# A change to an adapter, attention and expert layer on one core: first loads and adapter products regrouped, and the last rows' polynomials, weights and tiles reordered

**Trace summary.** The page is one execution under the profiler, slowest core; times in us unless marked ns, Lnnn a source line. Parts: engine busy times, 40 slices in busy tenths (PEclk is TensorE's granted clock), DMA queues, the critical chain, the costliest instruction groups (busy, mean ns, idle before and its releaser), DMA issues.

```text
span 741.4 us, 12203 instructions
## 1 busy us (share of the span) xinstructions
PE 712.9 (96%) x3669; PEld 600.8 (81%) x3669; DVE 418.9 (57%) x969; ACT 456.0 (62%) x1244; POOL 513.0 (69%) x489
## 2 busy tenths in 40 slices
PE   5999999999999999999999999999999898879998
PEld 4788888888888888888888888888878776657886
DVE  2643555555555555465555567677467654986333
ACT  4445665656766775666566767777576557546453
POOL 4568789768777987785469648876997778920630
PEclk9999999999999999999999999999999999789999
DMA  7624012102221322221001101121342331210001
GB/s 205 189 70 170 10 29 58 58 15 57 72 73 47 94 73 80 64 75 40 30 28 57 44 29 58 43 71 58 100 108 93 97 93 46 79 43 30 30 15 42
DMA packets 52944, 49.59 MB, mean 67 GB/s; under 512 B 4418, under 2 KB 39122, under 8 KB 52882
## 3 DMA queue, kind: packets, MB, share of 16 engines
q1 hardware_dynamic: 52162, 47.97, 22.0%
q10 hardware_dynamic: 432, 0.59, 0.3%
q0 software_dynamic: 288, 0.27, 0.1%
HBM read 46.72 MB, written 2.10 MB: 66 GB/s over the span
## 4 chain that ended last, share of the span: by engine, by line
PE 86%; DVE 5%; issue 2%; SPq 2%; ACT 2%; POOL 1%; DMA 1%; DVEq 0%; ACTq 0%
PE psum L1249 21%; PE psum L1250 21%; PE psum L1251 21%; PE psum L1375 7%; PE psum L1444 3%; PE psum L1445 3%; PE psum L1446 3%; PE psum L1361 2%; PE psum L1358 1%; PE psum L1472 1%; DMA angles<-c_sin 1%; POOL W_lo L1142 0%; SPq L472 0%; DVE late_prep L875 0%; DMA raw<-in_L_ffn_w 0%
## 5 line engine op out<-in xcount | busy, mean ns | idle before, releaser
L1142 POOL TENSOR_TENSOR W_lo<-raw,W_hi 128x512 fp32r<-128x512 f32 x132 | 171.8, 1323 | 15.0 <-ACT W_hi L570 15.0
L709 ACT ACTIVATE probs<-probs,neg_max 128x64 f32<-128x64 f32 (+1 forms) x256 | 93.0, 364 | 135.9 <-DVE neg_max L1032 135.9
L1223 POOL TENSOR_TENSOR probs<-probs,row_inv 128x128 f32<-128x128 f32 (+1 forms) x128 | 62.1, 506 | 122.7 <-DVE row_inv L861 122.5
L1249 PE MATMUL psum<-hT_hi,W_hi 128*128 128x512 f32 x320 | 129.9, 406 | 0.0
L1251 PE MATMUL psum<-hT_hi,W_lo 128*128 128x512 f32 x320 | 125.3, 392 | 0.0
L1250 PE MATMUL psum<-hT_lo,W_hi 128*128 128x512 f32 x320 | 125.2, 391 | 0.0
L1249 PE MATMUL psum<-W_hi,oT_hi 128*128 128x512 f32 x256 | 103.0, 402 | 11.0 <-DVE oT_lo L1006 8.7
L1172 POOL TENSOR_TENSOR rot_s<-rot_s,tables 128x512 f32<-128x512 f32 x80 | 103.2, 1290 | 6.1 <-ACT rot_s L599 5.6
L1250 PE MATMUL psum<-W_lo,oT_hi 128*128 128x512 f32 x256 | 101.6, 397 | 0.0
L1251 PE MATMUL psum<-W_hi,oT_lo 128*128 128x512 f32 x256 | 101.2, 395 | 0.0
L999 DVE TENSOR_TENSOR acc<-psum,acc 128x512 f32<-128x512 f32 x64 | 43.9, 686 | 81.8 <-PE psum L1251 81.8
(11 more groups left out here) (209 smaller groups left out, 1513.1 us busy)
## 6 DMA issues: line engine op xcount, KB each, us to landing
raw<-in_L_attn_Wq SPq DMA_DIRECT2D x48, 256.0 KB, 2.8
raw<-in_L_attn_Wo SPq DMA_DIRECT2D x48, 256.0 KB, 2.8
raw<-in_L_ffn_w SPq DMA_DIRECT2D x20, 256.0 KB, 2.8
raw<-in_L_attn_Wk SPq DMA_DIRECT2D x12, 256.0 KB, 2.8
raw<-in_L_attn_Wv SPq DMA_DIRECT2D x12, 256.0 KB, 2.9
acc<-in_x SPq DMA_DIRECT2D x4, 512.0 KB, 5.3
out<-acc SPq DMA_DIRECT2D x8, 256.0 KB, 2.0
b_bc<-in_L_ffn_b SPq DMA_DIRECT2D x2, 768.0 KB, 4.3
```

Source lines behind the costliest of these rows:

```text
L709: ins = act.activation(part, part, ACT.Exp, bias=neg_max[:, col:col + 1], accum_out=row_sum[:, col:col + 1])
L1142: pool.tensor_tensor(packed_view(lo, kind), split_view(raw_of(i), kind), packed_view(hi.bitcast(F32), kind), ALU.subtract).then_inc(s_lo, 1)
L1223: ins = pool.tensor_tensor(part, part, inv[:, :, th:th + 1].to_broadcast([P, 2, (th + 1) * H64]), ALU.mult)
L1249: pe.matmul(to, s_h, m_h, start=first and i == 0, stop=False)
```

**Timings so far.**

| what | value |
| --- | --- |
| time, median of 3 runs | 743.48 us (743.03 to 744.55) |
| time of the profiled execution | 743.39 us |
| span of the profiled execution | 741.4 us |
| mean granted TensorE clock | 0.988 |
| PE busy | 712.9 us, 96% |
| POOL (GpSimd) busy | 513.0 us, 69% |
| ACT (ScalarE) busy | 456.0 us, 62% |
| DVE (VectorE) busy | 418.9 us, 57% |

**Computes.**

```python
h  = x @ W.T + b + 2.0 * (x @ lora_As[slot]) @ lora_Bs[slot]   # one slot of rank 16 for each of 8 batch rows
q, k, v = h @ Wq, h @ Wk, h @ Wv                                # rotary embedding on q and k
x  = x + softmax(causal(q k^T / sqrt(128))) v @ Wo + bo
h2 = polynomial of degree 7 of x, eight coefficients
gate = softmax([h2, mean|text| / mean|vision|] @ gate_w + gate_b)
# the first token of a row picks 2 of 3 experts (tanh, gelu, silu) for the row
x  = x + sum over the 2 of share * (act(h2 @ w1[e] + b1[e]) @ w2[e] + b2[e])
```

**Patch.** In the first stage, all four parts of W are loaded by ScalarE's queue, x_early and x_late follow one another on SyncE's queue, adapters are asked for before the attention weights, and the angle tables move to GpSimd's queue. The adapters' high and low parts of four rows stand side by side in the 128 columns of one stationary tile, so that the adapter products take 16 matmuls for both halves instead of 24, and the products with lora_Bs 16 instead of 24; ScalarE swaps partition halves, and VectorE adds them. Ten matmuls on zeros are put ahead of the first stage, and its first products wait for the high parts alone. At the end, the expert layers of rows 0 to 2 start one step earlier, two turns move into step 66, the polynomials of rows 4 to 7 are spread differently over the steps, the transposes of h2 are spread among the expert layers, and the sums with b2 leave steps 61 to 64 of GpSimd's list and all stand at its end, in the order 0, 1, 2, 3, 7, 4, 5, 6.

```diff
-        (-1 if early else s - 1 + r, "O", a, r) for r in range(REP)] + [
-        (s + 3 + r, "O", b, r) for r in range(REP)]
...
+        (-1 if early else s - 1 + r - (u == 7 and r > 1), "O", a, r) for r in range(REP)] + [
+        (s + 3 + r + (u == 7 and r == 0), "O", b, r) for r in range(REP)]
...
-UP_STEPS = ((53, 54, 55, 55), (56, 57, 58, 59), (52, 54, 59, 60))
...
+UP_STEPS = ((53, 54, 55, 55), (57, 58, 58, 59), (52, 54, 59, 59))
...
+B2_ROWS = (0, 1, 2, 3, 7, 4, 5, 6)
...
-UPS_AT = {61 + u: (u,) for u in range(6)}
+UPS_AT = {60 + u: (u,) for u in range(6)}
...
@@ sync queue
-                if k % 2 == 0:
-                    sp.dma_start(W_sb[:, k * C:(k + 1) * C], W_T[:, k]).then_inc(s_WT[k], 16)
                 sp.dma_start(x_early[:, k * C:(k + 1) * C], x_T[:, k, 0:C]).then_inc(s_x_early[k], 16)
+            sp.dma_start(x_late[:].rearrange("p (k n) -> p k n", k=KT), x_T[:, :, C:2 * C]).then_inc(s_x_late, 16)
...
+            load_adapters(sp, (4, 5, 6, 7))
...
-            load_adapters(sp, (4, 5, 6, 7))
-            for to, src in (
-                    (bias_rows[0:KT, :], bias.rearrange("(k p) -> k p", p=P)), (lora_pick[:], c_lora),
-                    (bias_rows[KT:KT + NE * KT, :], b1.rearrange("e (k p) -> (e k) p", p=P))):
-                sp.dma_start(to, src).then_inc(s_small, 16)
-            sp.dma_start(x_late[:].rearrange("p (k n) -> p k n", k=KT), x_T[:, :, C:2 * C]).then_inc(s_x_late, 16)
-            for i, src in enumerate((c_cos[:, 0:P], c_sin[:, 0:P], c_cos[:, C:C + P], c_sin[:, C:C + P])):
-                sp.dma_start(angles[:, i * P:(i + 1) * P], src).then_inc(s_angles, 16)
+            for to in (lora_pick[0:H64, 0:HB], lora_pick[H64:P, 0:HB]):
+                sp.dma_start(to, c_lora[0:H64, 0:HB]).then_inc(s_small, 16)
...
-            sp.wait_ge(s_piece, len(PIECES))
-            for e in range(NE):
-                sp.dma_start(spare_v[:, e, HB:], b2[e].rearrange("(b t) -> b t", t=P).partition_broadcast(P)).then_inc(s_b2_first, 16)
...
-            sp.wait_ge(s_poly, B - 1)
+            sp.wait_ge(s_S, ITEMS)
             sp.dma_start(b2_bc[:], b2.rearrange("e c -> (e c)").partition_broadcast(P)).then_inc(s_b2, 16)
             for r in range(B):
+                sp.wait_ge(s_b2_sum, B2_ROWS.index(r) + 1)
...
@@ scalar
-            for k in (1, 3):
+            for k in range(KT):
                 act.dma_start(W_sb[:, k * C:(k + 1) * C], W_T[:, k]).then_inc(s_WT[k], 16)
+            for to, src in ((bias_rows[0:KT, :], bias.rearrange("(k p) -> k p", p=P)),
+                            (bias_rows[KT:KT + NE * KT, :], b1.rearrange("e (k p) -> (e k) p", p=P))):
+                act.dma_start(to, src).then_inc(s_bias_rows, 16)
...
-                    act.wait_ge(s_Y, ITEMS)
+                    act.wait_ge(s_last_heads, slot_part + 1) if slot_part < REP - 1 else act.wait_ge(s_Y, ITEMS)
...
+            act.wait_ge(s_x_late, 16)
+            for i in range(8, 12):
+                part(i)
+            for half in range(2):
+                act.wait_ge(s_lora[half], 16 * B)
+            for half in range(2):
+                ins = act.copy(la_hl_v[:, half, 0], la_raw_v[:, half])
+            ins.then_inc(s_la_hi, 1)
             for i in early[:2]:
                 split_hi(i)
             for half in range(2):
-                act.wait_ge(s_lora[half], 16 * B)
-            act.copy(la_hi[:].rearrange("p (c b r) -> p c b r", c=KT, b=B), la_raw_v)
-            act.copy(lb_hi[:], lb_raw[:]).then_inc(s_lora_hl, 1)
+                act.wait_ge(s_lb[half], 16)
+                act.copy(lb_hi[half][:], lb_raw[half][:]).then_inc(s_lb_hi, 1)
+            def swap_u(half):
+                act.wait_ge(s_u, half + 1)
+                act.wait_ge(s_la_lo, 1) if half == 0 else act.wait_ge(s_uT, 1)
+                act.copy(u_swap[0:H64], bank(6 + half)[H64:P])
+                act.copy(u_swap[H64:P], bank(6 + half)[0:H64]).then_inc(s_u_swap, 1)
+            swap_u(0)
             for i in early[2:4]:
                 split_hi(i)
-            act.wait_ge(s_x_late, 16)
-            for i in range(8, 12):
-                part(i)
-            for i in early[4:6]:
-                split_hi(i)
+            swap_u(1)
...
-                    act.wait_ge(s_S, ITEMS)
+                    act.wait_ge(s_piece, len(PIECES))
...
+                if n == 65:
+                    apply(4)
+                    apply(5)
...
+                if n == 63:
+                    apply(0)
+                    apply(1)
                 if n == 64:
                     terms(4)
-                    for i in range(0, 6):
-                        apply(i)
+                    apply(2)
+                    apply(3)
                 if n == 65:
                     terms(5)
                     apply(6)
                     apply(7)
                 if n == 66:
                     terms(6)
-                    for i in range(8, 12):
-                        apply(i)
             for i in range(APART, len(CHUNKS)):
                 split_hi(i)
-            terms(7)
             a_hi(0)
             a_hi(1)
+            for i in range(8, 12):
...
@@ vector
+            dve.memset(u_hl[:, 0:C].bitcast(F32), 0.0).then_inc(s_idle, 1)
...
-                dve.wait_ge(s_u, half + 1)
+                dve.wait_ge(s_u_swap, half + 1)
                 at = slice(half * C, (half + 1) * C)
-                link(dve.tensor_tensor(u_f[:, at].rearrange("p (b t) -> p b t", b=4),
-                                       bank(6 + half).rearrange("p (b t) -> p b t", b=4),
-                                       lora_pick[:, 4 * half:4 * half + 4].unsqueeze(2).to_broadcast([P, 4, P]),
-                                       ALU.mult))
-                link(dve.tensor_copy(u_hi[:, at], u_f[:, at]))
-                dve.tensor_tensor(u_lo[:, at], u_f[:, at], u_hi[:, at].bitcast(F32), ALU.subtract).then_inc(s_uT, 1)
...
+                link(dve.tensor_tensor(u_f[:, at], bank(6 + half), u_swap[:], ALU.add))
+                link(dve.tensor_tensor(u_f[:, at].rearrange("p (b t) -> p b t", b=HB),
+                                       u_f[:, at].rearrange("p (b t) -> p b t", b=HB),
+                                       lora_pick[:, 0:HB].unsqueeze(2).to_broadcast([P, HB, P]), ALU.mult))
+                link(dve.tensor_copy(u_hl[:, at], u_f[:, at]))
+                dve.tensor_tensor(u_hl[H64:P, at], u_f[H64:P, at], u_hl[H64:P, at].bitcast(F32),
+                                  ALU.subtract).then_inc(s_uT, 1)
...
-                dve.wait_ge(s_b2_sum, r + 1)
+                if u % (TOP * HB) == 0:
+                    dve.wait_ge(s_share, u // (TOP * HB) + 1)
+                if r == B - 1:
+                    dve.wait_ge(s_b2_sum, B2_ROWS.index(r) + 1)
...
-                if n in (65, 66):
-                    for i in range(3):
-                        poly_third(n - 61, i)
+                if n == 64:
+                    poly_third(4, 0)
+                if n == 65:
+                    poly_third(4, 2)
+                if n == 66:
+                    poly_third(5, 0)
             add_item(63)
+            poly_third(5, 1)
+            poly_third(5, 2)
+            a_lo(0)
             poly_third(6, 0)
-            add_b1(5)
+            a_lo(1)
...
@@ gpsimd
+            for i, src in enumerate((c_cos[:, 0:P], c_sin[:, 0:P], c_cos[:, C:C + P], c_sin[:, C:C + P])):
+                pool.dma_start(angles[:, i * P:(i + 1) * P], src).then_inc(s_angles, 16)
             load_adapters(pool, (0, 1, 2, 3))
+            pool.wait_ge(s_lora[0], 16 * B)
+            pool.dma_start(lb_rows(0, 1), lb_rows(0, 0)).then_inc(s_lb[0], 16)
+            pool.wait_ge(s_lora[1], 16 * B)
+            pool.dma_start(lb_rows(1, 1), lb_rows(1, 0)).then_inc(s_lb[1], 16)
...
-                half = r // HB
-                if r == 0:
-                    pool.wait_ge(s_b2_first, 16 * NE)
-                    pool.wait_ge(s_poly, HB)
-                if r == HB:
+                done = B2_ROWS.index(r)
+                if done == 0:
                     pool.wait_ge(s_b2, 16)
-                    pool.wait_ge(s_poly, B)
-                pool.wait_ge(s_share, half + 1)
+                pool.wait_ge(s_share, r // HB + 1)
+                pool.wait_ge(s_poly, B) if r == B - 1 else pool.wait_ge(s_moe, TOP * (r + 1))
...
-                if 61 <= n < 61 + HB:
-                    add_b2(n - 61)
             for i in range(APART, len(CHUNKS)):
                 split_lo(i)
-            for r in range(HB, B):
+            for r in B2_ROWS:
...
@@ tensor
-                ins = three(bank(6 + half), [(la_hi[:, k * P:(k + 1) * P], la_lo[:, k * P:(k + 1) * P], *x_half(k, half))
-                                             for k in range(KT)])
+                for k in range(KT):
+                    w = la_hl[:, (2 * k + half) * P:(2 * k + half + 1) * P]
+                    x_hi, x_lo = x_half(k, half)
```

(206 more changed lines are left out.)

14 lines of the change are left out of this document (5 added, 9 removed).

**Predicted.** TensorE was taken to bound the kernel nearly everywhere, busy 96% of the span. From 743.5 us, 6 us off at the start, 7 us off at the end and 1 us added gave about 731.5 us, range 725 to 739 us.

**Effect.** The edit saved 1.3% of the run time.

The changed kernel takes 734.63 us (median of 4 runs, 731.67 to 736.12); the kernel before took 744.01 us in the runs beside it (743.03 to 744.79). The ratio is 0.987, 95% interval 0.984 to 0.990. The profiled execution after took 731.67 us, span 729.9 us, mean granted clock 0.996: it is the fastest of the four, so the two profiles differ by 11.5 us where the medians differ by 9.4 us. How the same program can differ by some 3 us at its end from one execution to another is shown under the fifth experiment.

A forecast was written before the change was run, and what follows sets the result against it.

The forecast's parts named there:

- can win only at the two ends: Whole kernel: TensorE is busy 96% of the span, so gains come only where it waits or works slowly.
- The start, forecast at 6 us: First stage: earlier first matmul, full-speed first products and sixteen fewer adapter matmuls, together about 6 us.
- an earlier first matmul: Start: W and x on two queues, first products waiting for high parts alone; first useful matmul about 1 us earlier.
- full speed from the beginning: Start: first ten or so products spaced 0.23 us instead of 0.43 us, after matmuls on zeros; up to 2 us.
- 16 matmuls fewer: Start: sixteen of the adapters' matmuls go, at a spacing of 0.23 us; 3.7 us.
- the longer chain: Start: the chain through the swap and VectorE's sums should hide behind the base's products; no cost counted.
- the weights would be rounded in time: Start: the attention weights, though asked for later, should still be rounded in time; no cost counted.
- The ten matmuls on zeros, forecast at up to 2 us: Start: they fill part of TensorE's wait and let the first products run at full speed; up to 2 us.
- The worst case that was named: Start: ScalarE's swaps starve first projections by some 8 us, the end wins nothing; near 746 us; chance of slower 0.05.
- The end, forecast at 7 us: Last steps: moving b2 sums out and earlier polynomials shorten VectorE's chain, which TensorE waits for; about 7 us.
- Half of 11 us of TensorE's waits and half of some 4 us of slow matmuls: End: the shares of TensorE's waits for VectorE and of slow matmuls counted as won; about 7 us.
- GpSimd's sums give back less than 1 us at the last stores: Kernel's end: GpSimd's b2 sums, moved to the end, cost less than 1 us at the last stores.

The follow-up runs named there:

- the fifth experiment: The changed kernel with ScalarE rounding two more parts of the first attention weights ahead of its second swap of the adapters' halves; 735.51 us, ratio 0.9896.

**Why the prediction was nearly right, and which step of it failed.**

The forecast was 731.5 us; measured were 734.6 us, a gain of 9.4 us against 744.0 us. The main cause is at the end of the kernel: the new order of TensorE, ScalarE and VectorE, together with the removal of the b2 sums (the bias of the second expert layer) from the steps where GpSimd prepares the last weights. With the end's part of the change alone the kernel took 737.47 us beside 743.24 us, 5.5 us less by the ratio (0.9926, 0.9901 to 0.9951). Neither half of it works without the other. With the new order but the b2 sums of rows 0 to 3 left in their old steps, the kernel took 740.33 us, as much as with the new start alone (740.55 us); with the sums moved but the old order it took 741.67 us beside 743.24 us, about 1 us less by the ratio (0.9987, 0.9973 to 1.0001). In the changed kernel the move is worth 5.7 us (740.33 to 734.63 us). The step that failed is the start: counted at 6 us, it gave 2.6 us.

**That TensorE, busy 96% of the span, can win only at the two ends.** Right. The lead at the first scores (products of q and k, near 60 us), 2.8 us, was the same 2.8 us in the middle of the kernel (near 300 us).

**The start, forecast at 6 us.** The sum was 1 us for an earlier first matmul, up to 2 us for full speed from the beginning and 3.7 us for 16 matmuls fewer. This step failed: with the start's part alone the kernel gained 2.6 us (ratio 0.9965, 0.9950 to 0.9981). The terms themselves came. The first useful matmul started at 6.45 us instead of 8.45 us (2 us, where 1 was forecast), the ten slow products at the beginning were gone, and so were 16 of the adapters' matmuls: some 7.7 us. What failed is the step that the longer chain through ScalarE's swap of the adapter products' halves and VectorE's sums of them would hide behind other products, and that the weights would be rounded in time, so that nothing would be given back. TensorE's waits behind its first matmul rose from 0.6 to 4.9 us, among them 1.4 us for the products that went through the swap and 1.6 us for GpSimd's rotary product. A saving on TensorE was given back as waiting. The ten matmuls on zeros, forecast at up to 2 us, moved the first scores by 0.4 us (60.3 us with them, 60.7 us without): without them the kernel took 733.63 us, no more than with them, and the first products, slow again, mostly used up waits. Rounding two more weight parts earlier took TensorE's wait for GpSimd's rotary product from 1.6 to 0.2 us and raised the one for the swapped products from 1.4 to 2.5 us, since GpSimd's earlier subtractions stretched VectorE's last operation of that chain from 0.69 to 1.66 us; the time was no better (735.51 us). The worst case that was named, ScalarE's swaps starving the first projections by some 8 us, did not come. Which transfer or operation would have to be shortened first was not isolated.

**The end, forecast at 7 us, less 1 us at the last stores.** Right in size: the end's part alone gained 5.5 us (3.6 to 7.4 us by the interval of its ratio). Half of 11 us of TensorE's waits and half of some 4 us of slow matmuls were counted as won. In the profile of the end's part alone, 11.1 us fell to 6.4 us in 600 to 672 us, but 1.5 us of new waits stand behind that, so 3.2 us net; the whole change has the same waits to 0.1 us. The products that the trace shows at the lower level's spacing (0.43 us instead of 0.23 us) fell there from 32 to 20 in the same 72 us, some 2.4 us. In the profiled execution of the whole change, its fastest, they fell to 5, some 5.4 us, and the mean granted clock in 630 to 645 us was 0.89 instead of 0.74; so this part differs from one execution to another. The reason was half right. Taking the b2 sums away does shorten VectorE's operations (one polynomial operation 1.78 us before, 0.75 us with the sums moved alone), but that alone bought about 1 us, because GpSimd then waited 10.6 us for ScalarE to round the last weights, TensorE still waited 4.3 us for h2's low part, and 1.1 us went at the last stores. The prediction added the parts as if each stood alone; they are two conditions of the same start, that of the first product of the experts' second layer. It came at 639.66 us in the changed kernel, at 652.84 us with the sums left in, and at 653.45 us with the sums moved and the old order.

On the stretched operations: the Trainium skill, "SBUF — State Buffer", section "Who interferes with whom", says that a VectorE instruction with two SBUF inputs contends with a GpSimd instruction that reads SBUF, and one with at most one such input, outside the two-port modes, does not. The traces agree: the polynomial operations read two SBUF tiles and took 0.68 to 1.78 us, while VectorE's sums of a PSUM bank and an SBUF row (acc) had a median of 0.69 us and never took over 0.70 us.

**GpSimd's sums give back less than 1 us at the last stores.** Nearly: from the end of the last expert sum to the end of the span it is 3.6 us (726.26 to 729.9 us) where it was 2.5 us (738.94 to 741.4 us), so 1.1 us; the last of GpSimd's sums ends 0.5 us behind that last expert sum.

**The range, 725 to 739 us.** It held. The miss at the start (3.4 us) is larger than the miss of the whole (3.1 us); the two parts alone add up to 8.1 us where the whole change gave 9.4 us (7.4 to 11.9 us), so that they gain more together is not shown. The changed kernel's four runs spread over 4.4 us and the four of before beside them over 1.8 us, but 19 later runs of the kernel before spread over 3.9 us, so that the change widens the spread is not shown. The profiled execution of a kernel with the same end (two weight parts rounded earlier at the start) shows how some 3 us of it can arise: behind the same waits of 1.8 and 0.7 us the granted clock was 0.60 and 0.71 in 660 to 670 us, where it was 1.00 in the changed kernel's, and from the first expert sum to the end it took 87.4 us against 84.3 us.

**What to carry to other kernels.**

When two parts of a change each remove one of several things that the same instruction waits for, their worth is not a sum: find the instruction (here the first second-layer product), list everything that it waits for, and price the change by the last of them that is left. Matmuls saved, or sped up, in a stage whose end is set by transfers and by other engines become waits; look at when the stage's last input arrives before counting them. GpSimd's work moved earlier is not free either: beside it, a VectorE operation on two SBUF tiles took 1.66 us instead of 0.69 us. And a profile of the fastest run can overstate the gain: compare its own time with the median first.

**What the runs showed of the hardware.**

Behind the same waits of 1.8 and 0.7 us near 660 us, TensorE's products went on at full spacing in one execution (0.23 us, granted clock 1.00) and at the lower of its two levels in another (0.43 us, 14 products from 661.7 us on), with the same program there. The Trainium skill, "TensorE: Matmul & The Clock Gate", section "What's actually happening", says that the number of slow matmuls at the start of one kernel differs between runs; these two traces show the like in the middle, with 0 and 14 behind the same waits. At the very start the granted clock of the windows does not tell the level: it reads 1.00 in 8 to 18 us with and without the matmuls on zeros, while the spacing was 0.23 us with them and 0.43 us, until 11 us, without.
